# Hypergraph block: first and last group laid out anew, and the variance sums in PSUM

**Trace summary.** How to read it: one execution, slowest core, us unless ns; L and a number is a source line. 1 busy time by engine, 2 the same in 40 slices (tenths; PEclk the granted TensorE clock), 3 DMA queues, 4 the chain that set the end, 5 groups by cost and what they waited for, 6 DMA issues and landing times. The chain is left out here.

```text
span 558.9 us, 13409 instructions
## 1 busy us (share of the span) xinstructions
PE 540.2 (97%) x4012; PEld 498.6 (89%) x4012; DVE 434.1 (78%) x1048; ACT 421.7 (75%) x732; POOL 339.6 (61%) x343
## 2 busy tenths in 40 slices
PE   6999999999999999999999999999999999999983
PEld 5788999999999999999999999999999999999962
DVE  4777897777788777779777778877777877778876
ACT  3758887777878777888777787877788877777661
POOL 4575555676555577655567755556765555775653
PEclk9999999999999999999999999999999999999997
DMA  8122443234243233344134433423433422322112
GB/s 252 44 76 78 114 113 66 89 110 113 75 113 99 60 104 113 88 100 112 66 88 110 113 75 113 105 58 101 113 93 95 113 72 80 92 96 58 39 38 76
DMA packets 60744, 51.85 MB, mean 93 GB/s; under 512 B 6452, under 2 KB 56376, under 8 KB 60728
## 3 DMA queue, kind: packets, MB, share of 16 engines
q1 hardware_dynamic: 60728, 51.65, 34.3%
HBM read 34.80 MB, written 16.84 MB: 92 GB/s over the span
## 5 line engine op out<-in xcount | busy, mean ns | idle before, releaser
L373 POOL TENSOR_TENSOR sq_pair<-h_sq 128x512 f32<-128x512 f32 x64 | 84.4, 1339 | 172.5 <-ACT h_sq L491 172.5
L478 ACT ACTIVATE h_sb<-hid,b_col 128x512 f32<-128x512 f32 x128 | 87.3, 683 | 66.3 <-PE hid L1002 66.3
L1033 PE MATMUL ps_v<-w_hi,h_hi 128*128 128x258 f32 x512 | 137.2, 289 | 0.0
L1033 PE MATMUL ps_v<-w_lo,h_hi 128*128 128x256 f32 x512 | 134.0, 281 | 0.0
L1002 PE MATMUL hid<-u_hi,w_hi 128*128 128x512 f32 x256 | 104.4, 408 | 1.1 <-ACT u_hi L521 0.8
L1033 PE MATMUL ps_v<-w_hi,h_lo 128*128 128x258 f32 x512 | 103.8, 284 | 1.0 <-DVE h_lo L685 1.0
L1002 PE MATMUL hid<-u_hi,w_lo 128*128 128x512 f32 x256 | 101.0, 394 | 0.0
L537 ACT ACTIVATE out_sb<-z_sb,z_shift,z_rstd 128x256 f32<-128x256 f32 x124 | 64.4, 590 | 44.4 <-DVE z_shift L749 44.4
L1033 PEld LDWEIGHTS ps_v<-w_hi,h_hi 128*128 128x128 f32 x512 | 97.1, 190 | 0.1
L1033 PEld LDWEIGHTS ps_v<-w_lo,h_hi 128*128 128x128 f32 x512 | 96.4, 188 | 0.0
L685 DVE TENSOR_TENSOR h_lo<-h_sb,h_hi 128x1024 fp32r<-128x1024 f32 x64 | 80.0, 1250 | 9.6 <-ACT h_hi L486 4.2
(11 more groups left out here) (129 smaller groups left out, 1036.8 us busy)
## 6 DMA issues: line engine op xcount, KB each, us to landing
x_sb<-in_x SPq DMA_DIRECT2D x32, 512.0 KB, 5.8
out<-out_sb SPq DMA_DIRECT2D x31, 512.0 KB, 2.9
adj_sb<-in_adj SPq DMA_DIRECT2D x32, 256.0 KB, 5.8
d_inv_all<-d_inv_rows SPq DMA_DIRECT2D x30, 256.0 KB, 4.9
w_rows<-in_L_gnn_W SPq DMA_DIRECT2D x2, 512.0 KB, 5.4
out<-out_sb SPq DMA_DIRECT2D x2, 256.0 KB, 2.1
d_inv_rows<-d_inv SPq DMA_DIRECT2D x30, 2.0 KB, 1.4
gamma_all<-in_L_gnn_gamma SPq DMA_DIRECT2D x1, 256.0 KB, 7.4
```

The costliest lines, as they stand in the source:

```text
L373: nc.gpsimd.tensor_tensor(sq_pair[:, i], h_sq[:, 2 * i], h_sq[:, 2 * i + 1], ALU.add).then_inc(pair_ready, 1)
L478: nc.scalar.activation(h_sb[:, hb], ps_hid[hb % 2][:, :], ACT.Relu, bias=b1_col[:, hb:hb + 1]).then_inc(h_ready, 1)
L1033: last = nc.tensor.matmul(ps_v[:, b, 0:n], h[:, hb, nodes_b], w[:, hb, 0:n], start=(piece == 0 and i == 0), stop=(piece == 2 and i == 1))
```

**Starting point.**

| what | value |
|---|---|
| median of 3 runs | 561.27 us (560.73 to 561.33) |
| the profiled execution's own time | 560.78 us, with a span of 558.9 us |
| TensorE (PE) busy | 540.2 us, 97% of the span |
| VectorE (DVE), ScalarE (ACT), GpSimd (POOL) busy | 434.1, 421.7, 339.6 us |
| TensorE busy from 0 to 15.60 us | 10.26 us |
| TensorE busy from 15.60 to 33 us | 10.43 of 10.46 and 6.49 of 6.94 us |
| TensorE busy from 33 to 530 us | 495.14 of 497.00 us, granted clock 1.00 |
| TensorE busy from 530 to 559 us | 17.90 of 29.00 us, granted clock 0.89 |

**Reference program.**

```python
def hypergraph_conv(x, adj, W, b):
    H = (adj != 0).astype(x.dtype)                 # [128,128,128]
    w = adj.reshape(N, -1)[:, :C]                  # first row of each graph
    xw = einsum('ncd,hd->nch', x, W)
    Dn = einsum('nce,ne->nc', H, w); Dn = where(Dn > 0, 1/Dn, 0)
    Be = H.sum(axis=1);              Be = where(Be > 0, 1/Be, 0)
    m = Be[:, :, None] * einsum('nce,nch->neh', H, xw)
    return Dn[:, :, None] * einsum('nce,neh->nch', H, m) + b

h = relu(hypergraph_conv(x, adj, W1, b1))          # 256 -> 512
h = layer_norm(h, gamma, beta)                     # over 512, eps 1e-5
y = hypergraph_conv(h, adj, W2, b2)                # 512 -> 256
out = layernorm(x + (y + x))                       # x is [128, 128, 256], f32
```

**Patch.** The order of the calls in the prologue, in the first and in the last iteration is changed on all engines. In the prologue the first graphs' edge weights are split ahead of the first incidence matrix, ScalarE's spread of D comes between the two halves of w1, and u_hi comes ahead of group 1's incidence copies; the sums of group 0 go to ps_y and wait for the first of two copies only. t is spread by a transpose of a broadcast column, without t_wide. In the last iteration ScalarE no longer normalises group 29, which VectorE does; VectorE adds one pair of squares and the total, where GpSimd did both pairs; the pieces of `second` and `mix` are interleaved otherwise. The last group keeps its z rows in h_sq, moments and shifts have two buffers, group 31's products at_hi and at_lo, which nothing reads, are not made, and its last store is cut in three. q_sum and h_raw lie in a free corner of the PSUM tile ps_v.

```diff
+        q_sum, h_raw = ps_v[:, 0, 264:264 + G4], ps_v[:, 0, 272:272 + G4]
...
-        def sums_bank(k, off):
-            return ps_adj if isinstance(k, int) and grp(k, off) == 0 else ps_y
+        def z_rows_of(k, off):
+
+            if isinstance(k, int) and grp(k, off) == GROUPS - 1:
+                return h_sq[:, 0:2].rearrange("p h (c d) -> p (h c) d", d=d_in)
+            return z_sb[:, :]
...
-            for q in range(2):
-                sp.wait_ge(out_ready, n0 + 2 * q + 2)
-                sp.dma_start(out_dram[:, n0 + 2 * q:n0 + 2 * q + 2], out_sb[:, p, 2 * q:2 * q + 2]
+            for b, count in ((0, 2), (2, 1), (3, 1)):
+                sp.wait_ge(last_out_ready, b + count)
+                sp.dma_start(out_dram[:, n0 + b:n0 + b + count], out_sb[:, p, b:b + count]
                              ).then_inc(stored[p], 16)
...
             pool.wait_ge(edge_copied, 1)
+            pool.wait_ge(edge_inc_ready, 1)
...
@@ -432,16 +437,13 @@
                 add_pair(k, off, 1)
                 add_squares(k, off)
                 low_at(k, off)
-                low_at(k, off + 1)
 
             def last_iteration(k, off):
                 h_scale(k, off - 1, (0, 1))
                 residual(k, off, 0)
                 add_pair(k, off, 0)
-                add_pair(k, off, 1)
-                add_squares(k, off)
+                residual(k, off, 1)
                 z_scale(k, off - 1, (0, 1))
-                residual(k, off, 1)
 
...
-                low_at(k, off + 1)
+                if isinstance(k, int) and grp(k, off) == 1:
+                    low_at(k, off)
+                if exists(k, off + 2):
+                    low_at(k, off + 1)
...
+                last = nc.scalar.activation(inc_t_bf[:, :, :], turned_inc(k, off)[:, 0:256].bitcast(BF16), ACT.Copy)
+                if isinstance(k, int) and g == 0:
+                    last.then_inc(first_inc_ready, 1)
...
-            copy_inc_t_bf(0, 0)
-            copy_inc_t(0, 0)
             act.wait_ge(edge_turned, 1)
             act.wait_ge(edge_first, 2)
             nc.scalar.activation(edge_w[:, :], ps_v[:, 3, 0:graphs], ACT.Copy).then_inc(edge_copied, 1)
+            copy_inc_t_bf(0, 0)
+            copy_inc_t(0, 0)
             for db in range(DB):
                 act.wait_ge(w1_turned, db + 1)
                 nc.scalar.activation(w1_hi[:, db], ps_v[:, db], ACT.Copy).then_inc(w1_hi_ready, 1)
-            spread_columns(0, 0)
+                if db == 0:
+                    spread_columns(0, 0)
+            for db in range(DB):
+                u_high(0, 0, db)
             copy_inc_t_bf(0, 1)
             copy_inc_t(0, 1)
-            for db in range(DB):
-                u_high(0, 0, db)
...
-                spread_columns(k, off + 1)
+                at_high(k, off)
                 h_high(k, off, 0)
                 h_block(k, off, 2)
+                spread_columns(k, off + 1)
                 act.wait_ge(w2_turned, 1)
                 for i in range(2):
                     nc.scalar.activation(w2_hi[:, 2 * i:2 * i + 2, 0:d_in], ps_v[:, 2 + i], ACT.Copy
                                          ).then_inc(w2_hi_ready, 1)
                 h_block(k, off, 3)
-                h_high(k, off, 1)
                 copy_inc_t_bf(k, off + 2)
                 copy_inc_t(k, off + 2)
+                h_high(k, off, 1)
                 square(k, off, 0)
                 square(k, off, 1)
                 for db in range(DB):
                     u_high(k, off + 1, db)
-                weigh_edges(k, off + 2)
                 copy_inc_t_bf(k, off + 3)
                 copy_inc_t(k, off + 3)
-                at_high(k, off)
+                weigh_edges(k, off + 2)
                 at_high(k, off + 1)
 
             def last_iteration(k, off):
-                normalise(k, off - 2)
                 h_block(k, off, 0)
                 h_block(k, off, 1)
+                h_high(k, off, 0)
                 v_high(k, off - 1, 0)
-                h_high(k, off, 0)
-                v_high(k, off - 1, 1)
                 h_block(k, off, 2)
-                square(k, off, 0)
                 h_block(k, off, 3)
                 h_high(k, off, 1)
+                v_high(k, off - 1, 1)
+                square(k, off, 0)
                 square(k, off, 1)
                 normalise(k, off - 1)
...
-                wait(dve, out_ready, G4 * (g - 1) + 2 * q + 2)
-                nc.vector.scalar_tensor_tensor(z_sb[:, 2 * q:2 * q + 2].rearrange("p a d -> p (a d)"),
+                if not (isinstance(k, int) and g == GROUPS - 1):
+                    wait(dve, out_ready, G4 * (g - 1) + 2 * q + 2)
...
-            def centre_w2():
+            def mean_w2():
                 dve.wait_ge(w2_scaling, DB)
                 nc.vector.tensor_reduce(w2_sum[:, :], w2_scaled[:, :, :], AX.X, ALU.add).then_inc(w2_centring, 1)
                 dve.wait_ge(w2_centring, 1)
                 nc.vector.tensor_scalar(w2_mean[:, :], w2_sum[:, :], 1.0 / d_hid, None, ALU.mult
                                         ).then_inc(w2_centring, 1)
+
+            def centre_w2():
                 dve.wait_ge(w2_centring, 2)
...
+            split_first_edges()
             incidence(0, 0)
-            split_first_edges()
...
             w1_low(0)
+            incidence(0, 1)
             scale_at(0, 0)
-            incidence(0, 1)
...
                 dve.wait_ge(t_prep, DB)
                 nc.vector.tensor_reduce(t_col[:, :], w2_beta[:, :, :], AX.X, ALU.add).then_inc(t_prep, 1)
-                dve.wait_ge(t_prep, DB + 1)
-                for db in range(DB):
-                    nc.vector.tensor_scalar(t_wide[:, db], ones_sq[:, :], t_col[:, db:db + 1], None, ALU.mult
-                                            ).then_inc(t_prep, 1)
...
-            def normalise_last(q):
-                dve.wait_ge(z_rstd_ready, 2 * (GROUPS - 1) + q + 1)
-                dve.wait_ge(stored[1], 16 * PAIRS)
+            def normalise(k, off, q):
+                g, p, n = grp(k, off), off % 2, 2 * grp(k, off) + q
+                wait(dve, z_rstd_ready, n + 1)
+                wait(dve, stored[p], loads(k, off - 2) + 16)
+                done = last_out_ready if g == GROUPS - 1 else out_ready
                 for b in (2 * q, 2 * q + 1):
-                    nc.vector.tensor_scalar(out_sb[:, 1, b], z_sb[:, b], z_mv[:, b, 0:1], z_rstd[:, b:b + 1],
-                                            ALU.subtract, ALU.mult).then_inc(out_ready, 1)
+                    nc.vector.tensor_scalar(out_sb[:, p, b], z_rows_of(k, off)[:, b], z_mv[:, p, b, 0:1],
+                                            z_rstd[:, p, b:b + 1], ALU.subtract, ALU.mult).then_inc(done, 1)
...
             def first_iteration(k, off):
+                mean_w2()
                 read_sums(k, off + 1)
                 inverses(k, off + 1)
                 centre_w2()
...
+                incidence(k, off + 3)
                 h_low(k, off, 1)
-                beta_sums()
-                incidence(k, off + 3)
                 read_sums(k, off + 2)
                 inverses(k, off + 2)
+                beta_sums()
                 u_low(k, off + 1, 0)
                 u_low(k, off + 1, 1)
                 keep_t()
+
+            def add_last_squares(k, off):
+                g = grp(k, off)
+                dve.wait_ge(sq_ready, 2 * g + 2)
+                nc.vector.tensor_tensor(sq_pair[:, 1], h_sq[:, 2], h_sq[:, 3], ALU.add).then_inc(pair_ready, 1)
+                dve.wait_ge(pair_ready, 2 * g + 2)
+                dve.wait_ge(sq_turned, g)
+                nc.vector.tensor_tensor(sq_all[:, :], sq_pair[:, 0], sq_pair[:, 1], ALU.add).then_inc(sq_all_ready, 1)
...
                 sum_squares(k, off - 1)
                 h_means(k, off - 1, (0, 1))
                 h_variances(k, off - 1, (0, 1))
+                normalise(k, off - 2, 0)
+                normalise(k, off - 2, 1)
                 v_rows(k, off - 1, 0)
                 v_rows(k, off - 1, 1)
                 low_v(k, off - 1, 0)
-                low_v(k, off - 1, 1)
                 h_low(k, off, 0)
                 z_rows(k, off - 1, 0)
                 h_low(k, off, 1)
+                low_v(k, off - 1, 1)
+                z_moments(k, off - 1, 0)
+                add_last_squares(k, off)
                 z_rows(k, off - 1, 1)
-                z_moments(k, off - 1, 0)
                 z_moments(k, off - 1, 1)
                 z_variances(k, off - 1, 0)
                 z_variances(k, off - 1, 1)
@@ -864,6 +884,18 @@
                 h_means(k, off, (0,))
                 h_variances(k, off, (0,))
                 z_shifts(k, off - 1)
+                h_means(k, off, (1,))
+                h_variances(k, off, (1,))
+                v_rows(k, off, 0)
+                v_rows(k, off, 1)
+                z_rows(k, off, 0)
+                z_moments(k, off, 0)
+                z_variances(k, off, 0)
+                z_rows(k, off, 1)
+                z_moments(k, off, 1)
```

(128 more changed lines are left out.)

**Estimate beforehand.** TensorE was taken to bound the kernel, busy 495.14 of 497.00 us in the loop. Terms: 2.4 + 1.1 + 2.5 - 0.1 = 5.9 us gained, less 0.4 us for new waits: 555.8 us, range 553.6 to 558.6.

**After the run.** Run time went down by 1.1%.

The changed kernel takes 554.9 us (median of 6 runs, 554.28 to 555.98) where the kernel before takes 561.3 us beside it (560.53 to 562.08): a ratio of 0.9889, 95% interval 0.9875 to 0.9903, or 6.4 us less. Its profiled execution took 554.78 us, with a span of 552.9 us against 558.9 us.

What follows compares the result with a forecast made beforehand.

Steps and rivals of the forecast that it cites:

- the loop: Groups between 33 and 530 us: TensorE's work there stays as it is, so no move.
- the last group: Group 31 with the tail: 2.5 us back from TensorE's waits, 0.1 us lost behind it, 2.4 us together.
- the prologue: Stretch up to the first hidden product: earlier copies and one wait less give 2.4 us together.
- The copy that releases at_sb: Prologue: ScalarE's sq_all copy comes first, so at_sb can follow the incidence product, about 1.6 us won.
- the incidence product ahead of it: Prologue: a sums product that waits for one copy less gives some 0.2 us.
- the way from at_sb to the first hidden product: Prologue: group 1's incidence copies move behind u_hi, which the first hidden product waited for, about 0.6 us won.
- The first groups: Start of the loop: 0.92 and 0.5 us of waits go, 0.3 us comes back, net 1.1 us won.
- a wait for inc_t: First groups: this 0.92 us wait goes, since the copy no longer stands behind weigh_edges.
- other waits: First groups: waits beside the one for inc_t may give 0.5 us.
- The rival named beforehand: Loop: variance sums in PSUM lengthen the chain to v rows, 0.1 us a group, 564 us; slower at all: 0.04.
- The wait for the sum of squares: Last group: TensorE's 0.56 us wait goes, as VectorE adds the squares.
- the v rows behind the second half's variances: After the last group: the first v rows stand behind these variances, costing about 0.4 us.

**Why the prediction was right in its total and wrong in two of its terms.**

**The total.** Forecast were 555.8 us, 553.6 to 558.6; measured 554.9 us. That it fits so well is in part luck: the loop, forecast at nothing, gave 2.33 us, about what the last group was to give and did not. The main cause of the gain is the one named first, the prologue: the first hidden product starts at 12.21 us instead of 15.63, and the 3.42 us reach the end, since TensorE is busy almost without a gap from there to the last group (491.03 of 491.79 us in the loop). With ScalarE's prologue alone put back in the old order the first hidden product fell back to 14.42 us, the first iteration behind it stayed at 20.13 us (20.17 in the changed kernel), and the kernel took 558.28 us, where the changed kernel with nothing but its variance sums moved to SBUF took 556.09 us on the same chip. Of the 2.21 us by which the first hidden product came later, 0.31 arose ahead of ScalarE's moved calls; their order is worth 1.90 of the 3.42 us. The other 1.5 us were read from the trace alone.

**The prologue's size was taken too small,** 2.4 against 3.42 us. The copy that releases at_sb was forecast to be out of the way, and is: at_sb starts at 9.53 instead of 11.62 us. Of these 2.09 us the copy's place gave the 1.6 us forecast; the rest is the incidence product ahead of it, which was counted at 0.2 us and comes 0.47 us earlier, as the first edge weights are turned at 3.24 instead of 5.22 us and the sums wait for one copy less. The term most undersized is the way from at_sb to the first hidden product, counted at 0.6 us: 4.01 became 2.68 us, 1.33 us won. In the kernel before, u_hi had stood 1.35 us behind the first half of u (13.53 to 14.88 us), and the turning of group 1's incidence left the space between the two halves of u as well. How the gain divides among these small moves was read from the trace, not tried one by one.

**The first groups** were to give 1.1 us: 0.92 for a wait for inc_t, 0.5 for other waits, less 0.3 for a later half of h_hi. The stretch from the first hidden product of group 0 to that of group 1 gave 0.57 us. The wait for inc_t is gone, and about 0.3 us came back as forecast, though by way of VectorE: a wait for h_lo that was 0.45 us is now 0.74 us, since VectorE makes group 3's incidence (1.25 us) ahead of it. What failed is the 0.5 us of other waits: beside these two, TensorE had no idle time there to give back (1.38 of 20.74 us in all). The next two groups gave 0.3 us.

**The loop was to stay as it is, and gave 2.33 us.** The step that failed is "the change leaves its work there as it is, so the loop should not move". A group went from 16.489 to 16.413 us with the same instructions on TensorE and no wait in either trace (25 groups, from group 2 on). The cause is the place of the tiles in SBUF: with the bytes of the removed tiles allocated again and nothing else changed, a group took 16.490 us and the kernel 558.18 us, 2.1 us more than the 556.09 us with the new addresses on the same chip. 26 groups at 0.076 us make 2.0 of the 2.33 us; the other 0.3 us lie in the first two groups of the loop, where TensorE still waits. The 0.076 us come mostly with the 64 bytes that the two small variance tiles took ahead of h_var, h_rstd and the v and z tiles: these bytes alone give 16.460 us; t_wide's 1,024 bytes alone give 16.413 us, and with the 64 they add 0.03 us. Of the tiles that the 64 bytes move, TensorE reads only v_hi and v_lo in the loop, but with these bytes alone put back the second layer, which reads neither, lost more (its 48 products took 5.848 instead of 5.823 us a group) than the mixing, which reads both (12 products, 1.424 instead of 1.404 us). Which accesses meet there was not tried, and the mechanism stays open.

**The rival named beforehand,** that the variance sums in PSUM would lengthen the chain to the v rows, did not come: with the sums back in SBUF, behind all other tiles, a group took 16.414 us and the kernel's ratio was 0.9902 (0.9877 to 0.9926) against 0.9889. PSUM as such neither gained nor lost; the place that the sums left did.

**The last group was to give 2.4 us and gave none.** TensorE's part of it did shrink, 16.89 to 15.13 us, but the stretch behind it grew from 11.52 to 13.60 us. The step that failed was to count TensorE's waits as the bound of the end. The wait for the sum of squares, 0.56 us and forecast to go, became 0.76 us. The end hangs on VectorE's statistics of group 31: from the group's first hidden product to the row sums of its squares there were 14.05 us before (530.49 to 544.54), and 14.62 us after (524.17 to 538.79). These statistics come behind all else that VectorE does there, and the change gave VectorE more to do ahead of them: busy 13.88 us of 15.13 where it was 11.96 of 16.89. The normalisation of group 29 (1.38 us) and the two additions of squares (1.13 and 1.66 us) came to it. A subtraction of that size, also with two inputs in SBUF, takes 0.69 us where GpSimd has nothing to do (v_lo at 529.60 us); here GpSimd ran an addition of its own from 534.88 us on, which took 1.73 where its like takes 1.28 us. The Trainium skill says the same in "SBUF — State Buffer", section "Who interferes with whom": a VectorE instruction with two SBUF inputs contends with a GpSimd instruction that reads SBUF. The trace agrees, with 1.66 against 0.69 us.

So the row sums of squares started 0.5 us before TensorE's group ended (538.79 against 539.30 us), where they had been 2.8 us before it (544.54 against 547.38). GpSimd's pow for the first half's h_rstd started only at 540.34 us, behind the pow for group 30, and the v rows at 541.28 us. The forecast's 0.4 us for the v rows behind the second half's variances was thus not the cause: h_rstd itself ended only at 541.04 us. TensorE stood idle for 2.91 us, where its longest wait there was 1.6 us before, and from 542.2 to 546.7 us the granted clock was 0.56, close to the lower of its two levels, 1.2 against 2.4 GHz. Its two last mixing steps took 1.57 and 2.05 us instead of 1.13 each: 1.36 us more. The Trainium skill's "TensorE: Matmul & The Clock Gate", section "What's actually happening", describes an idle TensorE as halved in clock. The rows agree in that the lower clock follows the idle 2.91 us; TensorE had by then taken up work again, in the first of the two steps. In five other executions with this last group TensorE stood idle as long, 2.90 or 2.91 us, and the two steps took from 1.13 and 2.05 to 2.08 and 2.05 us; the stretch behind the group took 13.1 to 14.1 us accordingly, so up to 1 us of it goes with where the clock falls. With the whole last group put back in the old order the kernel took 555.13 us, ratio 0.9884 (0.9854 to 0.9915) against 0.9889: nothing lost. From the first hidden product of group 31 to the end its execution took 28.0 us, where the new order took 28.3 to 29.2 us in six. The three effects inside (VectorE's load, its contention with GpSimd, the clock) were read from the trace and not separated by runs.

**What to carry to other kernels.**

Where one engine has no gap from a point on, a microsecond won ahead of that point is a microsecond of the total, so look first at which copy stands behind which on the prologue's slowest chain. In a tail, follow the chain to the last store and not the busiest engine of the loop: shortening TensorE's part there only moved its wait behind it. And when an edit removes or resizes a tile, compare the loop with the old addresses padded back before the gain is put down to the edit.

**What was not expected of the hardware.**

The place of tiles in SBUF alone moved a loop bound by TensorE by 0.47% (16.490 against 16.413 us a group, the lower value in the changed kernel and in four edits of it that leave these 64 bytes out). The effect is not a sum of its parts: 0 for 1,024 bytes, 0.047 us for 64 bytes and 0.077 us for both, the first two from one execution each.
